# Sort copies earlier, spread weight splits, an earlier first decode and split offsets in a fused graph, attention and expert kernel

**Profile.** The page is one execution under the profiler, slowest core; times in us unless marked ns, Lnnn a source line. Parts: engine busy times, 40 slices in busy tenths (PEclk is TensorE's granted clock), DMA queues, the critical chain, the costliest instruction groups (busy, mean ns, idle before and its releaser), DMA issues.

```text
span 2321.9 us, 33223 instructions
## 1 busy us (share of the span) xinstructions
PE 2044.9 (88%) x10032; PEld 1609.2 (69%) x10033; DVE 1333.8 (57%) x2619; ACT 1051.2 (45%) x1674; POOL 1357.9 (58%) x1340
## 2 busy tenths in 40 slices
PE   0777759999999845789999999999999999999998
PEld 0444536666666534678787888787878787878888
DVE  8777767653333245456565656566656665656554
ACT  5767635444343322244444444444444444444456
POOL 3950000037777676777676767676767676767610
PEclk9988869999999968999999999999999999999999
DMA  4222111212131243343333333333333333434330
GB/s 146 97 85 82 55 60 41 72 38 94 57 112 57 94 116 99 101 114 101 103 101 102 101 103 100 104 102 103 111 93 110 98 108 95 111 92 110 95 29 16
DMA packets 155594, 209.35 MB, mean 90 GB/s; under 512 B 65345, under 2 KB 118713, under 8 KB 155321
## 3 DMA queue, kind: packets, MB, share of 16 engines
q0 software_dynamic: 55072, 131.06, 20.8%
q10 hardware_dynamic: 56988, 66.57, 8.4%
q1 hardware_dynamic: 43388, 9.87, 2.1%
HBM read 176.62 MB, written 30.78 MB: 89 GB/s over the span
## 4 chain that ended last, share of the span: by engine, by line
PE 67%; issue 5%; DVE 5%; ACT 4%; DMA 3%; POOL 2%; DVEq 0%; ACTq 0%; POOLq 0%; SPq 0%
PE ps L996 16%; PE ps L949 8%; PE ps L1028 7%; PE ps L1030 7%; PE ps L1029 7%; PE ps L941 6%; PE ps L1054 3%; PE ps L1055 3%; PE ps L1056 3%; POOL ring L415 2%; PE ps L923 2%; DMA ring<-xn_rows,gather_idx 2%; ACT h_h L763 2%; DVE x L1504 1%; PE ps L1083 1%
## 5 line engine op out<-in xcount | busy, mean ns | idle before, releaser
L415 POOL DMA_INDIRECT ring<-xn_rows,gather_idx x992 | 1012.2, 1020 | 405.5 <-issue 279.7
L762 ACT ACTIVATE whole<-ps,bn_t,bn_s 128x512 f32<-128x512 f32 (+2 forms) x416 | 313.2, 753 | 599.0 <-PE ps L1030 493.3
L996 PE MATMUL ps<-ring,select 128*128 x1960 | 486.0, 392 | 69.1 <-SPq L477 39.2
L400 POOL DMA_INDIRECT edge_table<-units,adr x233 | 233.6, 1003 | 416.0 <-DVE adr L1277 342.6
L996 PEld LDWEIGHTS ps<-ring,select 128*128 128x128 f32 x1960 | 370.5, 194 | 142.9 <-issue 86.8
L1511 DVE TENSOR_TENSOR h_l<-whole,h_h 128x512 fp32r<-128x512 f32 (+2 forms) x416 | 270.6, 660 | 218.3 <-ACT h_h L763 217.8
L763 ACT ACTIVATE h_h<-ps,bn_t,bn_s 128x512 fp32r<-128x512 f32 (+2 forms) x416 | 311.1, 748 | 0.0
L1457 DVE TENSOR_TENSOR select<-iota,row_of 128x512 f32<-128x512 f32 x245 | 168.6, 688 | 247.1 <-PE ps L996 222.3
L1054 PE MATMUL ps<-ew_h,h_h 128*128 128x256 f32 x784 | 232.5, 297 | 4.8 <-DVE x L1504 4.8
L1055 PE MATMUL ps<-ew_l,h_h 128*128 128x256 f32 x784 | 220.5, 281 | 0.0
L1056 PE MATMUL ps<-ew_h,h_l 128*128 128x256 f32 x784 | 220.0, 281 | 0.0
(11 more groups left out here) (233 smaller groups left out, 2966.8 us busy)
## 6 DMA issues: line engine op xcount, KB each, us to landing
ring<-xn_rows,gather_idx POOLq DMA_INDIRECT x992
xa<-in_x ACTq DMA_DIRECT2D x26, 512.0 KB, 3.3
xn_rows<-xa_n ACTq DMA_DIRECT2D x13, 512.0 KB, 3.5
xmid<-xmT ACTq DMA_DIRECT2D x13, 512.0 KB, 2.7
xmT<-xmid ACTq DMA_DIRECT2D x13, 512.0 KB, 5.3
xa_n<-xn_rows ACTq DMA_DIRECT2D x13, 512.0 KB, 6.3
xm_rows<-xa ACTq DMA_DIRECT2D x12, 512.0 KB
ew_in<-in_ew ACTq DMA_DIRECT2D x6, 1024.0 KB, 6.4
```

The lines of the kernel that those rows point to most:

```text
L415: pool.indirect_dma_start(ring[:, g * GT + t, :], None, xn_rows, bass.IndirectOffsetOnAxis(ap=gather_idx[:, g, t:t + 1], axis=0)).then_inc ...
L762: nc.scalar.activation(whole[:, half, 0:w], src_, func, **k)
L996: ins = mm(sums, select[:, buf[1], t, :], ring[:, bass.ds((q % IN_RING) * GT + t, 1), :], start=False, stop=False)
```

**Old kernel.**

| what | value |
|---|---|
| median of 3 runs | 2334.44 us (2328.17 to 2336.24) |
| the profiled execution, and its span | 2323.63 us, 2321.9 us |
| busy: TensorE, VectorE, ScalarE, GpSimd | 2044.9, 1333.8, 1051.2, 1357.9 us |
| share of the chain that ended last: PE, issue, DVE, ACT, DMA, POOL | 67%, 5%, 5%, 4%, 3%, 2% |
| matrix products of the gathered groups (PE, L996) | 486.0 us busy in 1960 records |
| gathers (POOL, L415) | 1012.2 us busy in 992 |
| DMA issues, from issue to landing (xmid, xm, xn, x, weights) | 2.7 to 6.4 us |

**Computes.**

```python
def reference(x, src, dst, edge_weight, ...):
    xn = layernorm(x)                                    # x: 6250 x 256
    # a graph product, linear attention and an MLP, all of xn
    x = x + segment_sum(edge_weight[:, None] * xn[dst], src, 6250) + mix(xn)
    x = x + ffn(layernorm(x))
    return x

def mix(fx):                                             # 8 heads of 32
    x_mid = layernorm(fx) @ Wx.T + bx
    q, k, v = softmax(x_mid @ Wq.T, -1), softmax(x_mid @ Wk.T, rows), x_mid @ Wv.T
    h = (q @ (k.T @ v)) @ Wo.T + bo + fx
    return gelu(layernorm(h) @ W1.T + b1) @ W2.T + b2 + h

def ffn(x):                                              # 8 experts, dense
    w = softmax(x @ Wr + br)                             # rows x 8
    h = relu(bn(x @ W1[e] + b1[e])); h = relu(bn(h @ W2[e] + b2[e]))
    return sum_e w[:, e] * (h @ Wo[e] + bo[e])
```

**Patch.** Four things change. In pass A, ScalarE does one sort step's copies ahead of the second normed form, not behind it. The low parts of the expert weights are taken in pieces of up to three operations behind each of the first groups, and no longer in two pieces of twelve behind the first two blocks. The first part of the row numbers is decoded before the last rows of pass B are added up, and no longer after they are stored. The product of the router's shares with the experts' offsets takes the type float32r: the shares are laid out as high, low and high parts in 24 columns, the offsets as high, high and low parts in 24 rows, so that one product with 24 rows stands for three with 8.

```diff
@@ -35,6 +35,7 @@
 LOADS = 6
 EW = LAYERS * EXP * KF
 BIAS_PARTS = 3
+SHARES = 3 * EXP
 SPLITS = 2 * EXP + 1
 BN_EPS = 1e-3
 
@@ -111,7 +112,7 @@
         bx_s = sb("bx_s", [P, KF])
         b1_s = sb("b1_s", [P, HM])
         br_b = sb("br_b", [P, EXP])
-        ebo_s = sb("ebo_s", [EXP, D])
+        ebo_s = sb("ebo_s", [SHARES, D], F32R)
         bnp = sb("bnp", [P, 10, EXP * KF])
         bn_s = sb("bn_s", [P, 2, EXP * KF])
         bn_t = sb("bn_t", [P, 2, EXP * KF])
@@ -193,6 +194,8 @@
             bias_part = [mb(f"bias_part{q}", [BIAS_PARTS, 2, D], BF16) for q in range(BIAS_PARTS)]
             bias_rows = mb("bias_rows", [BIAS_PARTS, 2, D], BF16)
             bias_ones = mb("bias_ones", [BIAS_PARTS, P], BF16)
+            ebo_in, ebo_h = mb("ebo_in", [SHARES, D]), mb("ebo_h", [SHARES, D], F32R)
+            is_low, is_high = mb("is_low", [SHARES, 1]), mb("is_high", [SHARES, 1])
 
             ekT = gT[:, 0:2, :]
             ek, vv = (gT[:, k:k + 2, :].rearrange("p a (t d) -> p (a t) d", d=D) for k in (2, 4))
@@ -206,7 +209,8 @@
         whole = sb("whole", [P, KF, CW])
         x2T = [sb(f"x2T_{q}", [P, KF, CW], F32R) for q in "hl"]
         rt, rmax = [sb(f"rt{b}", [P, CT, EXP]) for b in (0, 1)], sb("rmax", [P, CT])
-        wT = sb("wT", [EXP, CW])
+        rt3 = sb("rt3", [P, CT, 3, EXP], F32R)
+        wT = sb("wT", [SHARES, CW], F32R)
         h1 = [sb(f"h1_{q}", [P, 2, KF, CW], F32R) for q in "hl"]
         h2 = [sb(f"h2_{q}", [P, 2, KF, CW], F32R) for q in "hl"]
 
@@ -431,7 +435,7 @@
             np_ = 0
             small = [(lnp[:, 0, :], ln1_w), (lnp[:, 1, :], ln1_b), (lnp[:, 2, :], ln2_w), (lnp[:, 3, :], ln2_b),
                      (bx_s[:, :], bx), (b1_s[:, :], b1), *((bias_in[q:q + 1, r, :], a) for q in range(BIAS_PARTS) for r, a in enumerate((bo, b2))),
-                     (br_b[:, :], br), (ebo_s[:, :], ebo),
+                     (br_b[:, :], br), *((ebo_in[q * EXP:(q + 1) * EXP, :], ebo) for q in range(3)),
                      (wx_s[:, :, :], wx_t.rearrange("(k p) m -> p k m", p=P)),
                      (wo_s[:, :, :], wo_t.rearrange("(k p) m -> p k m", p=P)),
                      (w1_s[:, :, :], w1_t.rearrange("(k p) m -> p k m", p=P)),
@@ -622,10 +626,11 @@
                     norm(i + 2)
                 if more:
                     mid_evac(i + 1, 1 - b, it + b)
+                sort_copies(1)
                 if norms:
                     norm_twice(i + 2, b)
                     store_n(i + 2, b)
-                sort_copies(SORT_A[i] - 1)
+                sort_copies(SORT_A[i] - 2)
 
             a_straight(a_first, a_step)
             sort_copies(1)
@@ -783,7 +788,7 @@
             def experts(i, b, nt, between=None, next_input=None):
                 w = max(nt * P, MIN_W)
                 act.wait_ge(w_T, i + 1)
-                nc.scalar.activation(wT[:, 0:nt * P], ps[0:EXP, 7, 0:nt * P], ACT.Copy).then_inc(wT_ready, 1)
+                nc.scalar.activation(wT[:, 0:nt * P], ps[0:SHARES, 7, 0:nt * P], ACT.Copy).then_inc(wT_ready, 1)
                 for e in range(EXP):
                     if e + 1 < EXP:
                         relu(i, 0, e + 1, w)
@@ -1062,7 +1067,8 @@
 
                 pe.wait_ge(w_ready, i + 1)
                 for j in range(nt):
-                    ins = nc.tensor.transpose(ps[0:EXP, 7, j * P:(j + 1) * P], rt[b][:, j, :], ident[:, :])
+                    ins = nc.tensor.transpose(ps[0:SHARES, 7, j * P:(j + 1) * P],
+                                              rt3[:, j, :, :].rearrange("p q e -> p (q e)").bitcast(F32), ident[:, :])
                 ins.then_inc(w_T, 1)
                 for e in range(EXP):
                     if e + 1 < EXP:
@@ -1286,6 +1292,12 @@
                 link(V.tensor_tensor(bn_t[:, k, :], bn_t[:, k, :], bn_s[:, k, :], ALU.mult))
                 link(V.tensor_tensor(bn_t[:, k, :], bn_t[:, k, :], be_, ALU.add))
             v.sem_inc(bn_ready, 2)
+            link(V.tensor_copy(ebo_h[:, :], ebo_in[:, :]))
+            link(V.tensor_reduce(is_low[:, :], ident[0:SHARES, 2 * EXP:SHARES], AX.X, ALU.add))
+            link(V.tensor_scalar(is_high[:, :], is_low[:, :], -2.0, 1.0, ALU.mult, ALU.add))
+            link(V.tensor_scalar(ebo_in[:, :], ebo_in[:, :], is_low[:, 0:1], None, ALU.mult))
+            link(V.scalar_tensor_tensor(out=ebo_s[:, :], in0=ebo_h[:, :].bitcast(F32), scalar=is_high[:, 0:1], in1=ebo_in[:, :],
+                                        op0=ALU.mult, op1=ALU.add))
             V.memset(bias_ones[:, :], 1.0)
             link(V.tensor_copy(bias_part[0][:, :, :], bias_in[:, :, :]))
             link(V.tensor_tensor(bias_of[:, :, :], bias_in[:, :, :], bias_part[0][:, :, :], ALU.subtract))
@@ -1404,11 +1416,13 @@
                 v.wait_ge(y_sd, i + 1)
                 normalize(yn, h[b], CT, mv, sd, rstd).then_inc(y_ready, 1)
 
-            def mixed(i, b, nt, sort=0):
+            def mixed(i, b, nt, sort=0, between=None):
                 v.wait_ge(bx_in[b], (i + 2 - b) * 8)
                 xo = xb[b][:, 0:nt, :]
                 link(V.tensor_tensor(xo, xo, h[b][:, 0:nt, :], ALU.add))
                 sort_steps(sort)
+                if between:
+                    between()
                 v.wait_ge(mlp_ps, i + 1)
                 V.tensor_tensor(xo, xo, rows(6, nt), ALU.add).then_inc(xo_ready, 1)
 
@@ -1435,14 +1449,16 @@
                 if i == SORT_B_END - 1:
                     assert sorted_[0] == len(NET)
                     addresses()
-            mixed(FULL, 0, TAIL_T)
+            def first_indices():
+                v.wait_ge(head_loaded, 16)
+                decode(*idx_parts[0])
+
+            mixed(FULL, 0, TAIL_T, between=first_indices)
             v.wait_ge(xo_ready, CHUNKS + 1)
             v.wait_ge(xo_stored, 16 * (CHUNKS + 1))
             v.wait_ge(hid_ready, CHUNKS * HM + 1)
             v.wait_ge(mlp_ps, CHUNKS)
             v.sem_inc(mix_done, 2)
-            v.wait_ge(head_loaded, 16)
-            decode(*idx_parts[0])
             v.wait_ge(table_loaded, 16)
             for part in idx_parts[1:]:
                 decode(*part)
@@ -1489,7 +1505,13 @@
                 v.wait_ge(r_exp, i + 1)
                 link(V.tensor_reduce(m_, w_, AX.X, ALU.add))
                 link(V.reciprocal(m_, m_))
-                V.tensor_tensor(w_, w_, m_.unsqueeze(2).to_broadcast([P, nt, EXP]), ALU.mult).then_inc(w_ready, 1)
+                link(V.tensor_tensor(w_, w_, m_.unsqueeze(2).to_broadcast([P, nt, EXP]), ALU.mult))
+                if not (isinstance(i, int) and i == 0):
+                    v.wait_ge(w_T, i)
+                high = rt3[:, 0:nt, 0, :]
+                link(V.tensor_copy(high, w_))
+                V.tensor_copy(rt3[:, 0:nt, 2, :], high.bitcast(F32))
+                V.tensor_tensor(rt3[:, 0:nt, 1, :], w_, high.bitcast(F32), ALU.subtract).then_inc(w_ready, 1)
 
             def add_offsets(i, b, nt):
                 v.wait_ge(bias_ps, i + 1)
@@ -1526,11 +1548,12 @@
             for k in range(LEAD):
                 for s_ in range(SLOTS):
                     selects(starts, k, s_, (k + s_ + 1) % 2)
+                    spot = k * SLOTS + s_
+                    for c in range(spot * 6, min(spot * 6 + 6, EW), 2):
+                        v.wait_ge(ew_high, c // 2 + 1)
+                        V.tensor_tensor(ew_l[:, c:c + 2, :], ew_in[:, c:c + 2, :], ew_h[:, c:c + 2, :].bitcast(F32),
+                                        ALU.subtract).then_inc(ew_split, 1)
                 block_rows(0, k, 0)
-                for c in range(k * EW // LEAD, (k + 1) * EW // LEAD, 2):
-                    v.wait_ge(ew_high, c // 2 + 1)
-                    V.tensor_tensor(ew_l[:, c:c + 2, :], ew_in[:, c:c + 2, :], ew_h[:, c:c + 2, :].bitcast(F32),
-                                    ALU.subtract).then_inc(ew_split, 1)
             x2_stats(0, 0, LEAD)
             x2_scaled(0, 0, LEAD)
             low_x2(0, LEAD * P)
@@ -1606,7 +1629,7 @@
             c_ahead(v, lambda: None, c_step, c_last)
 
 
-N_PARAMS = 23 + 2 * BIAS_PARTS + 3 * (P // HD)
+N_PARAMS = 25 + 2 * BIAS_PARTS + 3 * (P // HD)
 
 
 # ---- launch: one core; the arrays are laid out as the program wants them ----
```

**Forecast.** It took VectorE's wait for ScalarE's copy to be on pass A's path, gathering to pace the first blocks and TensorE to limit the expert pass. Savings of 17 + 9 + 13 - 2 = 37 us gave 2297 us, range 2282 to 2315.

**Effect.** Change in run time: -1.7%.

The changed kernel takes 2292.07 us (median of 4 runs, 2290.46 to 2294.23), the kernel before, timed beside it, 2331.31 us: a ratio of 0.9833, with a 95% interval of 0.9806 to 0.986, or 39 us (33 to 45) less. The profiled executions have spans of 2288.7 and 2321.9 us, 33.2 us apart.

What follows compares the result with a forecast made beforehand.

Steps and rivals of the forecast that it cites:

- the main term: Pass A: the weight copy moved ahead of the second normed form saves about eleven steps some 1.5 us each, 17 us.
- the offset products: Expert pass: four products fall from 1.99 to about 0.46 us, 16 us over some eleven chunks, 13 us net.
- The normed form that moved back: Pass A: the second normed form, now behind the weight copy, is needed only a step later; no cost given.
- The sooner decode: Between the passes: the table's read lands about 3 us after issue, so gathering starts 5 us sooner and paces following blocks.
- The weight split: First gathered blocks: spreading the 7.54 us pieces that hold the selections up, while gathering mostly runs on, saves 4 us.
- the 9 us forecast for this stretch: Between the passes and the first blocks: 5 us from sooner gathering and 4 us from the spread weight split.
- The 3 us for VectorE's three operations: Expert pass: three more small VectorE operations before each chunk's router shares are ready may cost 3 of 16 us saved.
- The start: Kernel start: two more loads and five short chained operations add 2 us.
- The other way that was feared: Late normed form and longer share chain on the path, gathering pacing the experts: only costs, near 2344 us; slower given 0.03.

**Why the prediction was right, and where a step missed.**

Forecast were 37 us less (2297 us) and measured 39 (33 to 45; 2292.07 us). The mechanism of the main term held, two terms were off in size, and one step failed. That the sum came so close is in part luck: half of what the main term gave came by way of the clock, which the forecast had not counted, and the offset products gave less than forecast.

*The main cause, the sort copies ahead of the second normed form: forecast 17 us.* The mechanism is right. Pass A from its first to its last value product fell from 220.62 to 201.29 us, 19.3 us. It was 202.15 us with the copies as the only change, and 220.07 us again with the rest of the change but not the copies. Pass B has nearly the same length in all four (517.4 to 518.1 us from the last value product to the table's read), so what pass A won arrived there: the table is read 17.4 us sooner with the copies alone. VectorE's wait for the copies fell from 28.6 to 12.9 us, 15.7 us where eleven steps of 1.5 us were forecast, and TensorE's wait for the sum behind it from 48.4 to 31.7. But TensorE's idle time in pass A fell by only 9.7 us, as other waits grew (that for ScalarE's exponentials of the keys from 10.2 to 14.9 us). The other 9.6 us of the 19.3 are its busy time for the same products, at a mean granted clock of 0.91 for 0.87; the kernel with the copies alone shows the higher clock too, the one without them the lower. In timed runs the copies alone took 13 us off (7 to 19). The change without them took 2310.66 us, 19 us more than the changed kernel and 21 more than a kernel timed beside it on the same chip, the changed one with the small store of the indices put ahead of the large read of the table (2289.28 us). The normed form that moved back doesn't show as a limit: ScalarE, which does the exponentials behind it, still waits 25.4 us there for VectorE's maxima of the keys (34.8 before).

*The sooner decode: forecast was that gathering starts 5 us sooner and that this reaches the end.* This step failed, twice over. The decode did come 6 us sooner after the table's read, but the store of its 40 KB of indices then landed in 6.1 us where it had taken 1.5, since the 1856 KB read of the rest of the table was under way. With that read put behind the store, the store took 1.5 us again. So in the changed kernel the first gather was only 1.4 us sooner. And a sooner gather was worth nothing here. With this part alone, the time was the same within the noise (ratio 0.9998, 0.9976 to 1.0021) and the second chunk came 227.47 us after the table's read, for 226.99. Beside the spread weight split it gave nothing either: 219.68 us in the changed kernel, 219.36 with the spread split as the only change. VectorE's first selection stands behind the decode of the whole table, and it was no sooner for the sooner gather (18.3 to 19.2 us after the read in these kernels). With the small store ahead of the large read, the first gather came 4.65 us sooner still and the kernel stayed within 3 us; but there the rest of the table landed later and the first selection came 24.2 us after the read, so that run doesn't test the sooner gather by itself. In the Trainium skill, "DMA: Bandwidth & Descriptors", section "Issuing engines are not separate DMA queues", DMAs of all issuing engines end on the same 16 DMA engines and interleave there. The traces agree: the last store of pass B, which another engine issued, was held up as well (5.6 us, and 1.7 with the read put behind).

*The weight split: forecast 4 us.* Too small by the traces. In the kernel before, the two pieces of twelve operations stopped the selections, the ring filled, and GpSimd's gathers stood still for 6.2 us in one wait behind the second piece. Spread alone, the stretch to the second chunk took 7.6 us less and the kernel 5 us less (1 to 9). So the 9 us forecast for this stretch came out at 7.3, all of it from the split and none from the decode.

*The offset products: forecast 13 us net, 16 saved and 3 lost to VectorE.* The trace shows 9.4 over eleven chunks in the changed kernel and 9.8 with this part alone. The products went from 1.99 to 0.74 us, 1.25 saved for the 1.5 forecast, and a chunk without a stretch at the lower clock became 1.0 us shorter (113.49 and 112.54 us). The 3 us for VectorE's three operations were not spent: TensorE's idle time over the eleven chunks is 37.1 us before and 37.2 with this part alone. In the changed kernel the clock took some 1.7 us more: five of the eleven chunks have a stretch at 0.50, four in the kernel before.

*The start: forecast 2 us.* About right. The first value product came 3.4 us later in the changed kernel, but it stood at 64.3 to 65.8 us in the four kernels without the split offsets (65.1 in the mean) and at 66.7 to 68.0 in the four with them (67.4), so the part belongs to them and is worth some 2.3 us.

*The other way that was feared, the late normed form and the longer share chain on the path, near 2344 us:* it came about in no run. The slowest kernel with any part of the change is the one with the sooner decode alone, 2324.8 us.

What stays open: the four parts alone add up to 27 us by their medians, the whole change to 39. The intervals of the parts (each 4 to 6 us either way) nearly allow it. Part of the gap is in the time it is measured against: the kernel before took 2331.31 us beside the changed kernel (four runs), and 2324.56 (24 runs) and 2326.87 (11 runs) beside the others, from which the changed kernel's 2292.07 us is 32 to 35 us away, as in the profiles (33.2). The stretches at half clock, of which the profile of the copies alone has ten in eleven chunks and that of the changed kernel five, are large enough for the rest. What decides whether a chunk has one was not isolated, and with one profile of each kernel it isn't known whether they belong to the kernel or to the execution.

**What to carry to other kernels.**

When two engines hand work to each other in a loop, look for the hand-over that stands behind work nobody waits for yet, and put it first: here a wait of about 1.5 us that came back in each step of the loop, ahead of a sum that a third engine waits for, gave about half of the gain. A sooner start of a prefetch into a ring was worth nothing here, with the consumer's later stall or without it, as what consumes the rows began no sooner: look at what the consumer waits for first. And a small transfer issued behind a large one can pay for it (6.1 us for 1.5), so the sooner step has to be followed to where its data lands, not to where it is issued.

**What the runs showed of the hardware that was not expected.**

In pass A the same products cost TensorE less once its waits were shorter: its busy time fell from 157.9 to 148.3 us at a mean granted clock of 0.87 and 0.91; with the copies alone it was 149.2 at 0.91, with the rest alone 157.8 at 0.87. In pass C, short stretches at 0.50 (1.2 GHz of 2.4) followed TensorE's idle time at the turn of some chunks and not of others, and what they cost over eleven chunks (ten such stretches in one kernel and three in another with the same products there, 12.5 us apart) was as large as the effects to be measured.
